# Later places for weight splits and for the norm of x in the first stage of a two-layer kernel

### What is the reference?

```python
x = x + _L0_xattn_ref(_layernorm(x), ctx_2048, wq, wk, wv, wo, wk_ctx, wv_ctx, q_norm_w, k_norm_w)
x = x + _L0_ffn_ref(_layernorm(x), w_gate, w_up, w_down)
x = x + _L1_xattn_ref(_layernorm(x), ctx_2048, Wq, Wg, bg, Wkv, Wo)   # linear attention
x = x + _L1_ffn_ref(_layernorm(x), router_gate, expert_gate_up, expert_down)

# in _L1_xattn_ref, the part that depends on the context alone:
kvp = kv @ Wkv.T
k, v = jnp.split(kvp, 2, axis=-1)
k = _feature_map(k)            # where(k > 0, k + 1, exp(k))
kv_summary = jnp.einsum('bhsd,bhse->bhde', k, v)
k_sum = k.sum(axis=-2)
```

### What does the change do?

In the second and third batch the two weight quarters stand behind steps 5 and 6 instead of 3 and 5. In the fourth batch the context weights stand behind steps 2 and 4 instead of 1 and 3. The norm of x stands behind steps 4 and 5 of the whole stage instead of 2 and 3, and its turning and splitting (`turn_x`, `x_hi`, `x_lo`) behind steps 7 to 10 instead of 5 to 8. The order in which the DMA queue issues the loads is the same.

```diff
-L1_LOADS = [{0: 0, 1: 1}, {1: 2, 2: 3, 3: 4, 5: 5}, {1: 6, 2: 7, 3: 8, 5: 9}, {1: 10, 3: 11}]
-NORM_AT, LN_AT = 2, 5
+L1_LOADS = [{0: 0, 1: 1}, {1: 2, 2: 3, 5: 4, 6: 5}, {1: 6, 2: 7, 5: 8, 6: 9}, {2: 10, 4: 11}]
+NORM_AT, LN_AT = 4, 7
 L1_LAG = 5
 L1_RING = 7
 L1_BANKS = 4
```

### What does the profiler show before the change?

The page is one execution under the profiler, slowest core; times in us unless marked ns, Lnnn a source line. Parts: engine busy times, 40 slices in busy tenths (PEclk is TensorE's granted clock), DMA queues, the critical chain, the costliest instruction groups (busy, mean ns, idle before and its releaser), DMA issues.

```text
span 1259.8 us, 30143 instructions
## 1 busy us (share of the span) xinstructions
PE 1153.9 (92%) x11339; PEld 885.8 (70%) x11339; DVE 1011.3 (80%) x1953; ACT 814.8 (65%) x1897; POOL 824.8 (65%) x1010
## 2 busy tenths in 40 slices
PE   4988699999999999999999999999999987568898
PEld 3876477777777777878777787877778756236556
DVE  6666688888888888889888988889888877996752
ACT  4655577777777776776777677776767644347441
POOL 3974587876869596867868596867768532761132
PEclk9999899999999999999999999999999988989899
DMA  9990588867997779699788887777787989141043
GB/s 267 285 198 18 98 151 169 162 153 160 181 182 159 163 153 162 148 182 184 153 172 142 167 151 165 155 155 156 145 172 146 195 164 254 37 76 26 1 84 84
DMA packets 603889, 188.19 MB, mean 149 GB/s; under 512 B 581312, under 2 KB 596816, under 8 KB 603488
## 3 DMA queue, kind: packets, MB, share of 16 engines
q1 hardware_dynamic: 602720, 182.85, 71.2%
q0 software_dynamic: 1024, 3.42, 1.0%
HBM read 32.72 MB, written 8.26 MB: 33 GB/s over the span
## 4 chain that ended last, share of the span: by engine, by line
PE 71%; DVE 13%; ACT 6%; DMA 4%; issue 2%; SPq 2%; POOL 1%; ACTq 0%; POOLq 0%; DVEq 0%
PE PS L1341 15%; PE PS L1343 14%; PE PS L1342 14%; PE PS L1513 7%; PE PS L1509 6%; PE PS L1510 6%; DVE mx L1902 3%; DMA pT_l<-pl 2%; DVE pl L1922 2%; DMA stage<-in_ctxT 1%; ACT pr L1687 1%; PE PS L1460 1%; PE PS L1469 1%; SPq L1202 1%; DMA stage<-in_wv 1%
## 5 line engine op out<-in xcount | busy, mean ns | idle before, releaser
L1902 DVE TENSOR_REDUCE mx<-PS 128x1 f32<-128x512 f32 (+2 forms) x512 | 295.8, 621 | 109.7 <-PE PS L1343 108.1
L1509 PE MATMUL PS<-v_h,pT_h 128*128 128x129 f16 (+1 forms) x1856 | 223.7, 221 | 1.6 <-DMA pT_h<-ph 0.9
L1510 PE MATMUL PS<-v_l,pT_h 128*128 128x128 f16 (+1 forms) x1856 | 223.5, 219 | 0.0
L2152 POOL CAST ph<-pr_end 128x705 f16<-128x705 f32 (+1 forms) x128 | 108.5, 848 | 168.7 <-ACT pr_end L1687 168.5
L1341 PE MATMUL PS<-kT_h,qT_h 128*128 128x512 f16 (+2 forms) x512 | 182.0, 356 | 15.7 <-ACT pr L1687 15.7
L1687 ACT ACTIVATE pr<-PS,nb 128x1024 f32<-128x1024 f32 x128 | 144.3, 1127 | 67.9 <-DVE nb L1910 67.9
L1509 PEld LDWEIGHTS PS<-v_h,pT_h 128*128 128x128 f16 (+1 forms) x1856 | 181.6, 98 | 5.6 <-DMA pT_h<-ph 2.2
L1510 PEld LDWEIGHTS PS<-v_l,pT_h 128*128 128x128 f16 (+1 forms) x1856 | 181.8, 98 | 2.5
L1342 PE MATMUL PS<-kT_l,qT_h 128*128 128x512 f16 (+2 forms) x512 | 180.9, 353 | 0.0
L1343 PE MATMUL PS<-kT_h,qT_l 128*128 128x512 f16 (+2 forms) x512 | 180.8, 353 | 0.0
L1922 DVE TENSOR_TENSOR pl<-pr,ph 128x1024 f16<-128x1024 f32 x128 | 175.2, 1369 | 0.0
(11 more groups left out here) (291 smaller groups left out, 2849.9 us busy)
## 6 DMA issues: line engine op xcount, KB each, us to landing
stage<-in_ctxT SPq DMA_DIRECT2D x8, 800.5 KB, 7.5
weights_kept<-relay SPq DMA_DIRECT2D x30, 128.0 KB, 2.2
ctx_kept<-ctx SPq DMA_DIRECT2D x4, 800.5 KB, 10.9
ctx<-ctx_kept SPq DMA_DIRECT2D x8, 400.2 KB, 4.4
relay<-in_w_lanes SPq DMA_DIRECT2D x14, 204.9 KB, 3.9
stage<-in_wq SPq DMA_DIRECT2D x4, 512.0 KB, 4.8
relay<-in_wo SPq DMA_DIRECT2D x4, 512.0 KB, 4.0
pT_h<-ph SPq DMA_TRANSPOSE x128, 4.0
```

The source lines that it names most:

```text
L1509: mm(PS[:, OB, 0:DH + 1], pT_h[0:rows, slot, t, :], v_h[0:rows, par, v, :], start=t == 0, stop=False)
L1510: mm(PS[:, OB, 0:DH], pT_h[0:rows, slot, t, :], v_l[0:rows, par, v, :], start=False, stop=False)
L1902: dve.reduce_max(mx[:, c:c + 1], PS[:, c, 0:cols(u % LT, c)], AX_X).then_inc(mx_part, 1)
L2152: pool.tensor_copy(ph[:, slot, HALF:LAST + w], pr_end[:, 0:BANK + w]).then_inc(pool_hi, 1)
```

### How fast was the old version?

| | |
|---|---|
| time, median of 3 runs | 1259.92 us (1259.54 to 1269.46) |
| the profiled execution: its time, its span | 1261.59 us, 1259.8 us |
| mean granted TensorE clock | 0.976 |
| busy, share of the span: TensorE matmul, VectorE, ScalarE, GpSimd | 92%, 80%, 65%, 65% |
| chain of work that ended last, by engine | PE 71%, DVE 13%, ACT 6%, DMA 4% |
| DMA bytes in all, mean rate | 188.19 MB, 149 GB/s |

### Did it help?

About level: a run takes 0.39% less time than it did.

| | before | after |
|---|---|---|
| time, median of 12 runs | 1259.27 us (1254.07 to 1269.46) | 1254.73 us (1250.21 to 1258.57) |
| ratio, 95% interval | | 0.9961 (0.9942 to 0.998) |
| the profiled execution: its time, its span | 1261.59 us, 1259.8 us | 1250.89 us, 1249.1 us |

The change makes the kernel faster by 4.9 us (0.39% of 1259.27), with an interval of 2.5 to 7.3 us. The time after lies inside the forecast range, close to the forecast 1254 us.

What follows compares the result with a forecast made beforehand. TensorE was taken to bound the first stage, whose end releases the rest. Of 9.0 us at most (6.8 waiting, about 2.2 slow clock), only 4.6 + 1.3, about 6, was kept: 1254 us, range 1248 to 1260.5.

Steps and rivals of the forecast that it cites:

- the earlier batch's wait would be lost again: First stage: if TensorE reaches the third batch some 4 us earlier, it waits for transposes issued until 68.2 us.
- the second copy's gain: First stage, third batch: TensorE's wait for the second copy of G_s and the slow clock after it go, 4.6 + 1.3 us.
- the two terms: TensorE at the second copy of G_s: 4.6 us of waiting and 1.3 us of slow clock saved, about 6.
- The window from 80 to 87 us: TensorE after the second wait for G_s: clock of 0.81 granted in 7 us from 80, so some 1.3 us more.
- the clock falls behind each of the two waits: TensorE after each wait for a copy of G_s: lowered clock costs some 0.9 and 1.3 us, about 2.2 in all.
- the norm of x is neutral: First stage: moving the norm of x is about neutral, since the wait for it overlaps that for the first rows.
- The way to the other side: Batch two: TensorE waits for the last low half of x, with slow clock 4 us, giving 1264 us; slower by over 1% 0.03.

### Why was the prediction right, and which terms were mis-sized?

**The main cause.** ScalarE works through a fixed list, and in the kernel before, the copy of the finished summary out of PSUM stood behind the split of a weight quarter that had not landed. TensorE needs that copy and waited for it at the third batch 4.64 us in one profile and 3.88 in another, and ran the work behind it at a lowered clock. With that batch's two quarters alone put behind the copy, the first stage (up to its last copy of the summary) ended at 99.97 us instead of 106.58 and 106.24 (the 106.24 in a profile in which, as with these quarters alone, the clock had not fallen behind the earlier batch's wait). The whole change ended it at 99.97 and 101.72. With these quarters alone the kernel took 1253.5 us against 1257.57 (ratio 0.9974, 0.9955 to 0.9992). The whole change took 1254.73 us against 1259.27 (0.9961, 0.9942 to 0.998).

**That the place ahead of the copy counts, and not a shorter wait of ScalarE: right.** With the first of these quarters put one step later, but still ahead of the copy, ScalarE waited 4.10 us instead of 7.16, TensorE still 3.56 us, and the stage ended at 105.14 us.

**That the earlier batch's wait would be lost again: right for the whole change.** The forecast kept only the second copy's gain, since TensorE would then stand before the third batch's transposed rows. It did, 3.37 us and 3.20 us in two profiles, and the stage ended at 99.97 and 101.72 us, not sooner than with the third batch's quarters alone (99.97). Even in the kernel before, with the earlier wait still there, it stood 0.96 us before these rows in the profile in which the clock had not fallen behind that wait. No trace shows the earlier batch's part to add anything on top of the other; the times, 4.9 us (2.5 to 7.3) for the whole change and 3.3 us (1.0 to 5.7) for the third batch's quarters alone, are too uncertain to tell.

**The size of the two terms: the sum was near, its split was not.** The forecast was 4.6 us of wait plus 1.3 us of slow clock, 5.9. The stage ended 5.6 us sooner on the mean of two profiles each ((106.58 + 106.24)/2 - (99.97 + 101.72)/2), and the kernel was 4.9 us faster by the ratio. The wait that went was 4.64 us in one profile of the kernel before and 3.88 in the other. The slow clock behind it cost more than 1.3 us: the batch took 20.13 and 21.02 us instead of 18.4, so 1.7 and 2.6 us. The window from 80 to 87 us, from which the 1.3 was taken, cut off its start. But the whole change put about as much in its place, a term that the forecast did not have: the new wait for rows lowers the clock as well. From the end of that wait to the second transposes the granted clock was 0.68 and 0.53 in the two profiles of the kernel after, and TensorE took 4.78 and 6.11 us, against 3.29 us at full clock with the third batch's quarters alone (69.95 to 73.24), so 1.5 and 2.8 us more. So it reached the second transposes only 3.4 us sooner on the mean (78.99 and 77.76 against 74.11 and 75.85), less than 4.6. What made up for it is that TensorE took up the third batch's rows 1.6 and 0.7 us sooner (69.33 and 69.74 against 70.90 and 70.41), which the forecast had put at nothing. That the sum came out so close is in part luck.

**That the clock falls behind each of the two waits: not each time.** Behind the first one, priced at 0.9 us from the window 57 to 61 us, it was 0.73 from 54.06 to 57 us and 0.77 after that in the first profile of the kernel before, and cost about 1.7 us; in the second profile, behind a wait of 2.05 us, it stayed full. The forecast of 1254 us counted none of it.

**That the norm of x is neutral: right as far as the times tell, not in the trace.** Alone it gave 1257.58 us against 1257.57 (0.9977 to 1.0017), and TensorE's wait for the normalised x was replaced by one for the first rows, as foreseen. But the stage ended at 103.94 us in its one profile, and with the second batch's quarters alone at 104.48, some 2 us sooner than before. Both had a shorter wait for the second copy (3.06 and 1.45 us) and the full clock behind it. Each was profiled once. Whether this 2 us is worth anything in the time stays open: the intervals, 0.9977 to 1.0017 and 0.9976 to 1.0011, hold both 0 and 2 us. On top of the third batch's part, no trace shows either to add anything.

**The way to the other side did not come.** It was feared that TensorE would wait for the last low half of x, now two steps later, with 4 us in all. That half was done at 47.26 us and TensorE took up the summary that needs it at 47.39, without a wait. The margin is 0.13 us there and 0.32 in the second profile (47.65 and 47.97), so the fear was not idle.

**Not tried alone:** the context weights' later place in the fourth batch. With the third batch's quarters alone, and so without it, the stage ended at the same 99.97 us, but TensorE had reached the third transposes 0.86 us sooner there (91.65 against 92.51) and lost that again, 0.63 us of it waiting for ScalarE's copy of the turned summary, a wait that the whole change does not have. Whether the context weights' later place removed it is not shown.

### What carries over to other kernels?

On an engine that works in order, look at what stands behind a wait for a transfer: put results that another engine needs ahead of it, even if the wait itself stays. Price such a wait by the time until the waiting engine reaches the same point of the next batch, not by the wait alone: behind it the clock was lowered here, which added 1.7 to 2.6 us to 4.6 and 3.9 us. Of two waits of one engine in a row, removing the earlier one may only move it to the next transfer; remove the last one first. Here the earlier one removed alone became a wait of 4.39 us for the next transfer, and the time could not be told from the kernel before (ratio 0.9994, 0.9976 to 1.0011).

### What did the runs show of the hardware?

The cost of the lowered clock did not follow the length of the wait alone. Behind TensorE's wait for the first copy of G_s, one of 2.14 us (first profile of the kernel before) was followed by a granted clock of 0.73 from 54.06 to 57 us; one of 2.05 us (its second profile) and one of 2.16 us (third batch's quarters alone) were followed by 1.00, from 54.10 to 60 and from 54.78 to 73.24 us. Waits of 3.56 to 4.64 us for the second copy were followed by a batch of 20.13 to 21.02 us with a granted clock of 0.87 to 0.92, waits of 3.06 and 1.45 us by one of 18.46 us at 1.00. With the second batch's quarters alone moved, TensorE had just stood 4.39 us before the rows and worked at a granted clock of 0.67 from 71.98 to 77.11 us; it then had to wait 1.45 us for ScalarE's copy all the same, so part of what the clock lost there was covered by that wait.

The lowered clock is seen in the starts of matmuls of 256 columns. In the kernel before, behind the wait (timeline of TensorE):

```profile
79.65 0.42 PE L1341 MATMUL PS<-w_h,ctx 128*128 128x256 f16 x1
79.86 0.42 PE L1342 MATMUL PS<-w_l,ctx 128*128 128x256 f16 x1
```

and in the kernel after, at the same place of the program:

```profile
74.54 0.27 PE L1341 MATMUL PS<-w_h,ctx 128*128 128x256 f16 x1
74.65 0.27 PE L1342 MATMUL PS<-w_l,ctx 128*128 128x256 f16 x1
```

They start 0.21 us apart in the first and 0.11 us in the second, the levels of 1.2 and 2.4 GHz. The Trainium skill's page "TensorE: Matmul & The Clock Gate", section "Wait — 56ns, not 53.3ns?", states that back-to-back matmuls start their columns divided by 1.2 GHz apart at the low level, and their columns divided by 2.4 GHz plus about 2.5 ns at the high one; for 256 columns that is an estimate of 213 and 109 ns. The trace agrees.
